# Feed-forward of a six-stage block: the convolution's first tap in PSUM, and the next batch's projections at other tiles

## The chip, the cores and the metric

One core of one Trainium2 chip. The metric is device time of one execution in microseconds; the kernel before takes 2843.12 us, the median of three runs (2841.62 to 2844.32). Names of engines: PE is TensorE's matmuls and PEld its weight loads, DVE is VectorE, ACT is ScalarE, POOL is GpSimd, SP is SyncE, which issues the transfers.

## The reference, cut to what matters

Six residual stages with a layer norm behind each, over 4 batches of 1024 tokens of 512 features: attention in causal windows (a), attention over 64 context rows (b), a gated low-rank layer (c), flow attention (d), context attention (e) and a quantised feed-forward with a convolution (f). The change is in (f):

```python
h = bit_linear(x, w1)                    # x rounded to 8 bits per token, w1 to {-1, 0, 1}; 512 -> 2048
h = depthwise_conv1d(h.transpose(0, 2, 1), conv_w, conv_b)   # three taps along the tokens
h = jax.nn.silu(h.transpose(0, 2, 1))
x = _layernorm(x + bit_linear(h, w2))    # 2048 -> 512; h rounded by its own largest value per token
```

## The kernel before, in words

All engines walk one list of steps, written out by `schedule(b)` for each batch (L132 on). Each engine takes from a step what is its own part, in the order of the list, and waits on semaphores; so the position of a step in the list sets its place in every engine's queue.

The feed-forward runs over 4 quarters of 256 tokens (s), each with 16 tiles of 128 hidden features (m); tile n = 16 s + m is one step `f_hidden`. For a tile TensorE makes the hidden values (4 matmuls, L818) in a bank of a ring of three (`dve_ring`, banks 3 to 5). VectorE scales them by the tokens' units into `f_g` (L1359, 258 columns: one token more at each side). ScalarE makes two taps of the convolution: the middle one with the bias into `f_a` (L1017) and the first one into `f_z` (L1019). VectorE adds the last tap into `f_a` (L1119, one tile later in its queue), GpSimd adds `f_z` (L1423), and ScalarE takes the silu of two tiles at a time into `f_y` (L875).

When a quarter's 16 tiles are through, its second half of work runs beside the next quarter's tiles, at offsets from the tile that follows the quarter: `f_absmax` twice (L1371, VectorE, the maximum over half of the hidden tiles; the second time also over both, L1375), `f_abs` (two transposes on TensorE, L826, then VectorE's chain to the scale), `f_scale` (the scale spread over partitions, L832, copied by ScalarE, L1025), `f_times` (8 multiplications, L456, on GpSimd, for the last quarter on VectorE), `f_quant` (4 roundings on ScalarE, L1032), `f_part` (for each of the two token tiles t and each k of 4: four matmuls with w2, L845, the first k with a constant matmul ahead, L842, accumulated in bank 6 + t), `f_out` (residual L1397 and statistics on VectorE, rstd on GpSimd) and `f_norm`. For the last quarter this comes after the tiles.

Among the tiles stand also: the end of stage (e) for the second half of the tokens (`e_turn`, `e_out`, L792, L798, layer norm from L1332), `f_round` and `f_turn` (rounding of the second half's x, L1338 to L1347, and its transposes, L806, copied by ScalarE, L1005, with `f_unit`, L809 and L1007), without which tile 16 can't start; and, but for the last batch, work of the next batch: 12 projections of stage (a) (`next`: 4 f32 matmuls, two passes each, L467 or L473, and a ScalarE copy) and transposes of its x (`ahead`, L511, copied at L888). All that ScalarE empties goes through `act_ring`, banks 0 to 2.

The next batch's first scores wait for all `f_out` of this one (`a_begin`).

Of the kernel before, what the change touches and what calls it, by code (L numbers as in the profile page):

```python
# [131 lines left out]
def schedule(b):  # L132
# [72 lines left out]
    steps.append(("f_turn", 0))  # L205

    at = {}
    for s in range(NSUB):
        last = s == NSUB - 1
        later = [(-4, ("f_absmax", s, 0)), (4, ("f_absmax", s, 1)), (6, ("f_abs", s)), (8, ("f_scale", s)),  # L210
                 (30, ("f_out", s, 0)), (31, ("f_out", s, 1)), (33, ("f_norm", s, 0)), (34, ("f_norm", s, 1))]
        later += [(8 if last else 8 + 2 * i, ("f_times", s, i)) for i in range(M // 2)]
        later += [(11 + 4 * k, ("f_quant", s, k)) for k in range(4)]
        later += [(16 + 4 * k + t, ("f_part", s, t, k)) for k in range(4) for t in range(2)]
        for offset, step in later:
            at.setdefault(M * (s + 1) + offset, []).append(step)
    for n, step in ((1, ("e_turn", 1)), (1, ("e_out", 1, 0)), (3, ("e_out", 1, 1)), (5, ("f_round", 1))):
        at.setdefault(n, []).append(step)
    if b < B - 1:
        for n, step in zip((1, 3, 5, 6, 10, 13, 19, 25, 31, 35, 41, 47), FIRST_PROJECTIONS):  # L220
            at.setdefault(n, []).append(("next", step))
        for n, t in ((7, 4), (7, 5), (8, 6), (8, 7)):
            at.setdefault(n, []).append(("ahead", t))
    at.setdefault(7, []).append(("f_turn", 1))
    for n in range(NSUB * M):
        steps += [("f_hidden", *divmod(n, M))] + at.pop(n, [])
# [133 lines left out]
def sequence(nc, dram, sb, banks, sems):  # L360
# [3 lines left out]
    now = [0]  # L364
# [21 lines left out]
    def ring_of(name):  # L386
        for ring in (dve_ring, turn_ring, turn_act_ring, a_ring):
            if ring.holds(name):
                return ring
        return act_ring  # L390

# [27 lines left out]
    def query_ring(n):  # L419
        return act_ring if n < Q_SLOTS else a_ring  # L420
# [37 lines left out]
    with nc.Block() as block:  # L458

        @block.tensor  # L460
        def _(pe):
# [26 lines left out]

            for now[0], step in order:
                kind, *arg = step  # L490
                if kind == "a_begin":
# [3 lines left out]
                elif kind == "a_end":  # L495
                    for ring in (a_ring, turn_ring, turn_act_ring):
                        ring.drained(pe)
                elif kind == "transpose":
                    stage, t = arg
                    normed(pe, stage - 1, t + 1)  # L500
                    bank = act_ring.claim(pe, step)
                    for c in range(C):
                        last = nc.tensor.transpose(bank[:, heads(c)], x[:, t, heads(c)], ident[:])  # L503
                    last.then_inc(act_ring.filled, 1)
                elif kind == "ahead":
# [1230 lines left out]
```

## Time and profile before

| | before |
|---|---|
| median of three runs | 2843.12 us |
| the profiled execution | 2844.8 us, of which the span is 2842.7 us |
| busy in the span: PE, DVE, ACT, POOL | 2391.8, 1667.9, 1208.3, 719.7 us |
| mean granted TensorE clock | 0.942 |

The span runs from the first to the last instruction on the chip; what is left of an execution's time lies around it. Busy time of an engine is the sum of its instructions; idle time stands with the instruction that ended it and, after an arrow, what released it. A granted clock of 1.00 is TensorE's full speed of 2.4 GHz, 0.50 is 1.2 GHz. An instruction's printed time overlaps by some tenths of a microsecond with the next one's on the same engine, so rates are better read from starts.

### The profile page before, as it was taken

How to read it: one execution, taken by the hardware profiler on the slowest of the kernel's cores; microseconds unless marked ns; L12 is line 12 of the kernel's file. 1: busy time of each engine (PE TensorE's matmuls, PEld its weight loads, DVE VectorE, ACT ScalarE, POOL GpSimd, SP SyncE). 2: the span in 40 equal slices, each digit the busy share in tenths (PEclk: the TensorE clock that was granted, in tenths of full speed). 3: DMA queues.
4: the chain of work that ended last, by engine and by line, in shares of the span. 5: the costliest groups of instructions: out<-in, count | busy, mean ns of one | idle time of the engine just before them, and what ended most of it. 6: DMA issues, size and time to landing. Idle time of an engine off the chain costs nothing.

```text
span 2842.7 us, 36165 instructions
## 1 busy us (share of the span) xinstructions
PE 2391.8 (84%) x12664; PEld 1303.0 (46%) x12680; DVE 1667.9 (59%) x3068; ACT 1208.3 (43%) x2782; POOL 719.7 (25%) x1001
## 2 busy tenths in 40 slices
PE   4979999977688999997778899997877899999666
PEld 2555544434355544354336554443434655445232
DVE  2374643467866462556877655165786746434697
ACT  5473312237566322125757441212675733122274
POOL 0002131035600232013630113102471021310365
PEclk9999999988899999998989999999889999999777
DMA  6101010010030100010020010101003010100000
GB/s 245 45 2 53 21 41 30 1 45 1 23 103 10 63 29 15 30 45 1 8 85 34 18 57 27 45 0 45 1 8 117 2 53 22 41 0 1 0 1 30
DMA packets 58984, 99.37 MB, mean 35 GB/s; under 512 B 13364, under 2 KB 13748, under 8 KB 58296
## 3 DMA queue, kind: packets, MB, share of 16 engines
q1 hardware_dynamic: 58808, 97.06, 10.1%
q8 instruction: 106, 1.74, 0.2%
q14 instruction: 70, 0.57, 0.1%
HBM read 88.66 MB, written 8.39 MB: 34 GB/s over the span
## 4 chain that ended last, share of the span: by engine, by line
PE 60%; DVE 26%; issue 5%; ACT 5%; POOL 2%; DVEq 0%; POOLq 0%; ACTq 0%
PE psum L473 20%; PE psum L467 16%; DVE neg_max L1112 6%; PE psum L560 3%; DVE f_am L1371 3%; PE psum L544 3%; DVE f_a L1119 2%; PE psum L610 2%; DVE f_g L1359 2%; DVE turned L1134 2%; ACT xT L885 1%; DVE bn L1062 1%; PE psum L752 1%; PE psum L818 1%; PE psum L845 1%
## 5 line engine op out<-in xcount | busy, mean ns | idle before, releaser
L467 PE MATMUL psum<-xT,weights 128*128 128x512 f32 x1152 | 513.0, 599 | 9.2 <-ACT xT L885 6.0
L467 PEld LDWEIGHTS psum<-xT,weights 128*128 128x128 f32 x1152 | 217.9, 193 | 269.4 <-issue 260.7
L473 PE MATMUL psum<-weights,mixed 128*128 128x512 f32 x768 | 337.4, 595 | 3.1 <-DVE mixed L1315 3.1
L864 ACT ACTIVATE prob<-psum,neg_max 128x128 f32<-128x128 f32 (+3 forms) x512 | 265.3, 543 | 96.6 <-DVE neg_max L1112 96.6
L473 PE MATMUL psum<-weights,xT 128*128 128x512 f32 x640 | 289.2, 596 | 2.7 <-DVE recip L1272 1.9
L1112 DVE TENSOR_REDUCE neg_max<-psum 128x1 f32<-128x128 f32 (+3 forms) x512 | 211.2, 484 | 101.5 <-PE psum L553 72.1
L1414 POOL TENSOR_SCALAR var<-stats 128x1 f32<-128x1 f32 x192 | 64.9, 338 | 794.4 <-DVE stats L1063 794.4
L1423 POOL TENSOR_TENSOR f_a<-f_a,f_z 128x256 f32<-128x256 f32 x256 | 192.5, 757 | 227.6 <-DVE f_a L1119 225.9
L560 PE MATMUL psum<-ident,prob 128*128 128x128 f32 x1280 | 168.2, 274 | 83.2 <-DVE turned L1134 83.2
L473 PEld LDWEIGHTS psum<-weights,mixed 128*128 128x128 f32 x768 | 143.0, 190 | 180.2 <-issue 172.9
L1093 DVE TENSOR_TENSOR x<-psum,x 128x512 f32<-128x512 f32 x128 | 88.4, 690 | 219.8 <-PE psum L473 157.5
L1017 ACT ACTIVATE f_a<-f_g,conv_b,conv_w 128x256 f32<-128x256 f32 x256 | 152.8, 597 | 150.0 <-DVE f_g L1359 149.9
L818 PE MATMUL psum<-f_xqT,w 128*128 128x258 bf16 x1024 | 165.0, 307 | 40.0 <-DVE f_g L1359 34.8
L1119 DVE SCALAR_TENSOR_TENSOR f_a<-f_g,conv_w,f_a 128x256 f32<-128x256 f32 x256 | 175.7, 686 | 25.4 <-ACT f_a L1017 24.9
L560 PEld LDWEIGHTS psum<-ident,prob 128*128 128x128 f32 x1280 | 139.9, 141 | 105.9 <-ACT prob L864 98.3
L473 PEld LDWEIGHTS psum<-weights,xT 128*128 128x128 f32 x640 | 117.9, 191 | 143.5 <-issue 143.3
L885 ACT COPY xT<-psum 128x512 f32<-128x512 f32 x128 | 66.1, 600 | 268.1 <-PE psum L503 268.1
L1134 DVE COPY turned<-psum 128x512 f32<-128x512 f32 x160 | 110.1, 688 | 99.7 <-PE psum L560 99.7
L1444 POOL COPY a_spread<-a_rcp 128x512 f32<-128x512 f32 x32 | 19.7, 615 | 575.1 <-DVE a_rcp L1139 575.1
L818 PEld LDWEIGHTS psum<-f_xqT,w 128*128 128x128 fp8e4 x1024 | 106.5, 108 | 124.3 <-DVE f_g L1359 48.1
L1068 DVE TENSOR_SCALAR x<-x,stats,rstd 128x512 f32<-128x512 f32 x192 | 128.1, 667 | 50.8 <-POOL rstd L1416 50.8
L1359 DVE TENSOR_TENSOR f_g<-psum,f_unit 128x258 f32<-128x258 f32 x256 | 107.2, 419 | 80.2 <-PE psum L818 80.1
(248 smaller groups left out, 3983.9 us busy)
## 6 DMA issues: line engine op xcount, KB each, us to landing
mixed<-in_x SPq DMA_DIRECT2D x8, 1024.0 KB, 8.1
x<-in_x SPq DMA_DIRECT2D x8, 1024.0 KB, 8.3
out<-x SPq DMA_DIRECT2D x16, 512.0 KB, 2.8
w1f<-in_w SPq DMA_DIRECT2D x4, 1024.0 KB, 8.0
w2f<-in_w SPq DMA_DIRECT2D x4, 1024.0 KB, 15.3
weights<-in_a_k SPq DMA_DIRECT2D x4, 1024.0 KB, 10.3
weights<-in_a_q SPq DMA_DIRECT2D x4, 1024.0 KB, 5.1
weights<-in_a_v SPq DMA_DIRECT2D x4, 1024.0 KB, 5.2
```

Source lines behind the costliest of these rows:

```text
L467: last = mm(bank[:, 0:n], weights[weight][:, c, heads(g)], rhs(c), start=(c == 0), stop=(c == C - 1))
L473: last = mm(bank, lhsT(c), weights[weight][:, c, :], start=(c == 0), stop=(stop and c == C - 1))
L560: last = nc.tensor.transpose(bank[:, heads(k)], sb["prob"][:, (G * i + j) % PROB_SLOTS, heads(k)], ident[:])
L818: last = mm(bank[:, 0:SUB + 2], sb["w1"][:, c, heads(m)], sb["f_xqT"][:, c, SUB * s:SUB * s + SUB + 2], start=(c == 0), stop=(c == C - 1))
L864: last = run(sb["prob"][:, slot, o:o + keys], bank[:, o:o + keys], ACT.Exp, bias=sb["neg_max"][:, n, qc, j:j + 1], accum_out=sb["a_sum"][: ...
L1017: run(sb["f_a"][:, i, :], g[:, 1:SUB + 1], ACT.Identity, scale=sb["conv_w"][:, m, 1:2], bias=sb["conv_b"][:, m:m + 1]).then_inc(q["f_tap_d ...
L1068: v.tensor_scalar(x[:, t, :], x[:, t, :], sb["stats"][:, t, 0:1], sb["rstd"][:, t:t + 1], ALU.subtract, ALU.mult).then_inc(counter("x_norm ...
L1112: last = v.tensor_reduce(sb["neg_max"][:, n, qc, j:j + 1], bank[:, o:o + P * (qc + 1)], AX.X, ALU.max, negate=True)
L1119: v.scalar_tensor_tensor(sb["f_a"][:, i, :], sb["f_g"][:, i, 2:SUB + 2], sb["conv_w"][:, m, 2:3], sb["f_a"][:, i, :], ALU.mult, ALU.add).t ...
L1134: v.tensor_copy(dst, turn_ring.take(dve, step)[:, 0:dst.shape[1]]).then_inc(turn_ring.freed, 1)
L1359: v.tensor_tensor(sb["f_g"][:, n % DEPTH, :], bank[:, 0:SUB + 2], sb["f_unit"][:, SUB * s:SUB * s + SUB + 2], ALU.mult).then_inc(dve_ring. ...
L1423: g_.tensor_tensor(a, a, sb["f_z"][:, n % DEPTH, :], ALU.add).then_inc(q["f_conv_done"], 1)
```

## The change

- ScalarE's first tap is written to one of two PSUM banks (1 and 2, by turns) and comes ahead of the middle tap, which now goes to `f_z`. VectorE's last tap reads the bank and writes `f_a`. ScalarE waits, from the third tile on, until the last tap two tiles earlier has read the bank.
- While the feed-forward runs (`f_begin` to the next batch's `a_end`), all that ScalarE empties goes through `f_ring`, banks 0 and 7, instead of `act_ring`.
- The output tiles of the feed-forward all use bank 6, but the very last of a batch, which uses bank 7. The second tile's matmuls of a quarter stand behind the first tile's `f_out`; only in the last quarter both go side by side.
- `f_turn` of the second half is cut into five steps, at tiles 8 to 12, with an `ahead` beside each of tiles 8 to 11. `f_abs` and `f_scale` move one tile earlier.
- The next batch's projections move from behind tiles 1, 3, 5, 6, 10, 13, 19, 25, 31, 35, 41, 47 to 1, 3, 5, 6, 14, 21, 30, 37, 46, 53, 62, 69 (69 stands behind the last tile), and stand first among the steps behind their tile.

```diff
+    steps += [("f_turn", 0, t) for t in range(WT)] + [("f_unit", 0)]
...
-        later = [(-4, ("f_absmax", s, 0)), (4, ("f_absmax", s, 1)), (6, ("f_abs", s)), (8, ("f_scale", s)),
-                 (30, ("f_out", s, 0)), (31, ("f_out", s, 1)), (33, ("f_norm", s, 0)), (34, ("f_norm", s, 1))]
+        later = [(-4, ("f_absmax", s, 0)), (4, ("f_absmax", s, 1)), (5, ("f_abs", s)), (7, ("f_scale", s))]
         later += [(8 if last else 8 + 2 * i, ("f_times", s, i)) for i in range(M // 2)]
         later += [(11 + 4 * k, ("f_quant", s, k)) for k in range(4)]
-        later += [(16 + 4 * k + t, ("f_part", s, t, k)) for k in range(4) for t in range(2)]
+        later += [(15 + 4 * k, ("f_part", s, 0, k)) for k in range(4)]
+        later += [(16 + 4 * k if last else 29 + k // 2, ("f_part", s, 1, k)) for k in range(4)]
+        later += [(28, ("f_out", s, 0)), (31, ("f_out", s, 1)), (31, ("f_norm", s, 0)), (33, ("f_norm", s, 1))]
         for offset, step in later:
             at.setdefault(M * (s + 1) + offset, []).append(step)
...
+    for t in range(WT):
+        at.setdefault(8 + t, []).append(("f_turn", 1, t))
+    at.setdefault(8 + WT, []).append(("f_unit", 1))
     if b < B - 1:
-        for n, step in zip((1, 3, 5, 6, 10, 13, 19, 25, 31, 35, 41, 47), FIRST_PROJECTIONS):
-            at.setdefault(n, []).append(("next", step))
-        for n, t in ((7, 4), (7, 5), (8, 6), (8, 7)):
-            at.setdefault(n, []).append(("ahead", t))
-    at.setdefault(7, []).append(("f_turn", 1))
+        for t in range(WT, T):
+            at.setdefault(4 + t, []).append(("ahead", t))
+        for n, step in zip((1, 3, 5, 6, 14, 21, 30, 37, 46, 53, 62, 69), FIRST_PROJECTIONS):
+            at.setdefault(n, []).insert(0, ("next", step))
...
+    f_ring = Ring(nc, now, [banks[0], banks[7]], q["f_ring_filled"], q["f_ring_freed"])
+    first_taps = banks[1:3]
+    def f_out_bank(t):
+        return banks[7 if t == T - 1 else 6]
...
-                    bank = banks[6 + t]
+                    bank = f_out_bank(2 * s + t)
                     if k == 0:
-                        if s > 0:
-                            pe.wait_ge(q["f_out_taken"], at("f_out_taken", 2 * s - 1 + t))
+                        if 2 * s + t == T - 1:
+                            f_ring.drained(pe)
+                        elif s + t > 0:
+                            pe.wait_ge(q["f_out_taken"], at("f_out_taken", 2 * s + t))
...
-                    run(sb["f_a"][:, i, :], g[:, 1:SUB + 1], ACT.Identity, scale=sb["conv_w"][:, m, 1:2],
+                    if n >= 2:
+                        act.wait_ge(q["f_tap2_done"], at("f_tap2_done", n - 1))
+                    run(first_taps[n % 2][:, 0:SUB], g[:, 0:SUB], ACT.Copy, scale=sb["conv_w"][:, m, 0:1])\
+                        .then_inc(q["f_tap_done"], 1)
+                    run(sb["f_z"][:, i, :], g[:, 1:SUB + 1], ACT.Identity, scale=sb["conv_w"][:, m, 1:2],
                         bias=sb["conv_b"][:, m:m + 1]).then_inc(q["f_tap_done"], 1)
-                    run(sb["f_z"][:, i, :], g[:, 0:SUB], ACT.Copy, scale=sb["conv_w"][:, m, 0:1]).then_inc(q["f_tap_done"], 1)
...
                 v.scalar_tensor_tensor(sb["f_a"][:, i, :], sb["f_g"][:, i, 2:SUB + 2], sb["conv_w"][:, m, 2:3],
-                                       sb["f_a"][:, i, :], ALU.mult, ALU.add).then_inc(q["f_tap2_done"], 1)
+                                       first_taps[n % 2][:, 0:SUB], ALU.mult, ALU.add)\
+                    .then_inc(q["f_tap2_done"], 1)
```

## Rows read from the trace of the kernel before

**Rows 1.** Busy time by stretch, first and last loop: us, then each engine, clock, DMA.

```profile
606.90:755.00 148.10, 112.01 (x477) 59.71 (x476) 116.77 (x198) 98.01 (x191) 80.42 (x98) 0.87 0.01 4
...
2669.70:2806.20 136.50, 79.50 (x365) 42.73 (x364) 118.90 (x198) 89.52 (x175) 80.70 (x98) 0.71 0.01 5
```

**Rows 2.** VectorE's lines, first feed-forward: busy us, mean ns | idle before, releaser.

```profile
L1119 DVE SCALAR_TENSOR_TENSOR f_a<-f_g,conv_w,f_a 128x256 f32<-128x256 f32 x64 | 43.3, 677 | 6.8 <-ACT f_a L1017 6.6
L1371 DVE TENSOR_REDUCE f_am<-f_y 128x256 f32<-128x2048 f32 x8 | 29.4, 3678 | 0.4 <-ACT f_y L875 0.4
L1359 DVE TENSOR_TENSOR f_g<-psum,f_unit 128x258 f32<-128x258 f32 x64 | 26.8, 419 | 23.5 <-PE psum L818 23.5
```

**Rows 3.** Single lines over the span: ns minimum/median/maximum, first and last start.

```profile
L1359 DVE TENSOR_TENSOR f_g<-psum,f_unit x256: 402/420/431, 606.9 to 2805.8; 128x258 f32<-128x258 f32 x128
L1119 DVE SCALAR_TENSOR_TENSOR f_a<-f_g,conv_w,f_a x256: 452/604/1344, 608.0 to 2808.1; 128x256 f32<-128x256 f32 x128
L1019 ACT ACTIVATE f_z<-f_g,conv_w x256: 493/496/508, 607.9 to 2806.7; 128x256 f32<-128x256 f32 x128
L1025 ACT COPY f_s2b<-psum x16: 347/352/373, 672.8 to 2820.1; 128x256 f32<-128x256 f32 x16
```

**Rows 4.** ScalarE's timeline over two tiles: start us, us, instruction.

```profile
655.27 0.59 ACT L1017 ACTIVATE f_a<-f_g,conv_b,conv_w 128x256 f32<-128x256 f32 x1
...
657.05 0.62 ACT L875 ACTIVATE f_y<-f_a 128x512 f32<-128x512 f32 x1
657.58 0.59 ACT L1017 ACTIVATE f_a<-f_g,conv_b,conv_w 128x256 f32<-128x256 f32 x1
```

**Rows 5.** VectorE's timeline, first batch; in brackets idle before and releaser.

```profile
641.80 0.43 DVE L1359 TENSOR_TENSOR f_g<-psum,f_unit 128x258 f32<-128x258 f32 x1 [6.25 <-PE psum L818]
...
649.33 3.67 DVE L1371 TENSOR_REDUCE f_am<-f_y 128x256 f32<-128x2048 f32 x1
...
677.89 0.43 DVE L1359 TENSOR_TENSOR f_g<-psum,f_unit 128x258 f32<-128x258 f32 x1 [4.74 <-PE psum L818]
...
681.20 3.71 DVE L1371 TENSOR_REDUCE f_am<-f_y 128x256 f32<-128x2048 f32 x1
...
747.47 3.70 DVE L1371 TENSOR_REDUCE f_am<-f_y 128x256 f32<-128x2048 f32 x1
```

**Rows 6.** TensorE's timeline, first batch, tiles 8 to 26.

```profile
635.66 0.38 PE L806 MATMUL psum<-ident,f_xq 128*128 128x128 bf16 x4 [2.77 <-ACT a_k L891]
...
657.23 3.60 PE L473 MATMUL psum<-weights,xT 128*128 128x512 f32 x8
660.66 1.48 PE L818 MATMUL psum<-f_xqT,w 128*128 128x258 bf16 x12
666.21 0.69 PE L826 MATMUL psum<-ident,f_am 128*128 128x128 f32 x2 [4.06 <-DVE f_am L1375]
...
672.04 5.37 PE L467 MATMUL psum<-xT,weights 128*128 128x512 f32 x8
```

**Rows 7.** TensorE's timeline, first batch, tile 1.

```profile
609.77 3.78 PE L798 MATMUL psum<-ctx_rows,e_pT 128*128 128x512 f32 x4 [1.31 <-ACT e_pT L999]
613.34 4.01 PE L467 MATMUL psum<-xT,weights 128*128 128x512 f32 x8
```

**Rows 8.** ScalarE's timeline, first batch, the four f_turn copies of the second half.

```profile
637.79 2.06 ACT L1005 COPY f_xqT<-psum 128x512 bf16<-128x512 bf16 x4
```

**Rows 9.** TensorE's and VectorE's timeline, end of the first batch.

```profile
753.76 0.61 PE L842 MATMUL psum<-col_sum,off 128*128 128x512 f16 x1 [5.43 <-DVE x L1397]
...
774.17 0.75 DVE L1397 SCALAR_TENSOR_TENSOR x<-psum,f_uh,x 128x512 f32<-128x512 f32 x1
...
774.97 0.39 PE L842 MATMUL psum<-col_sum,off 128*128 128x512 f16 x1 [2.29 <-DVE x L1397]
...
776.78 6.21 PE L845 MATMUL psum<-w,f_hq 128*128 128x512 fp8e4 x28
...
784.55 1.15 PE L544 MATMUL psum<-a_k,a_q 32*128 32x128 f32 x16 [1.56 <-DVE x L1397]
```

More of the change, by code:

```diff
@@ L386, in ring_of @@
     def ring_of(name):
-        for ring in (dve_ring, turn_ring, turn_act_ring, a_ring):
+        for ring in (dve_ring, turn_ring, turn_act_ring, a_ring, f_ring):
             if ring.holds(name):
@@ L405, in xT_ready @@
         elif now[0] > 0:
-            eng.wait_ge(act_ring.freed, act_ring.names[now[0] - 1, ("ahead", t)] + 1)
+            ring = f_ring if (now[0] - 1, ("ahead", t)) in f_ring.names else act_ring
+            eng.wait_ge(ring.freed, ring.names[now[0] - 1, ("ahead", t)] + 1)
     def weight_ready(eng, name):
@@ L500, in _ @@
                     normed(pe, stage - 1, t + 1)
[L501 removed]
+                    bank = act_banks().claim(pe, step)
                     for c in range(C):
                         last = nc.tensor.transpose(bank[:, heads(c)], x[:, t, heads(c)], ident[:])
[L504 removed]
+                    last.then_inc(act_banks().filled, 1)
                 elif kind == "ahead":
@@ L768, in _ @@
                     xT_ready(pe, 4, WT * w + WT - 1)
-                    bank = act_ring.claim(pe, step)
+                    bank = act_banks().claim(pe, step)
                     for c in range(C // 2):
@@ L800, in _ @@
                 elif kind == "f_turn":
-                    w, = arg
-                    for t in range(WT):
-                        pe.wait_ge(q["f_xq_ready"], at("f_xq_ready", WT * w + t + 1))
-                        bank = act_ring.claim(pe, ("f_turn", WT * w + t)).bitcast(BF16)
-                        for c in range(C):
-                            last = nc.tensor.transpose(bank[:, heads(c)], sb["f_xq"][:, WT * w + t, heads(c)], sb["ident16"][:])
-                        last.then_inc(act_ring.filled, 1)
+                    w, t = arg
+                    pe.wait_ge(q["f_xq_ready"], at("f_xq_ready", WT * w + t + 1))
+                    bank = act_banks().claim(pe, step).bitcast(BF16)
+                    for c in range(C):
+                        last = nc.tensor.transpose(bank[:, heads(c)], sb["f_xq"][:, WT * w + t, heads(c)], sb["ident16"][:])
+                    last.then_inc(act_banks().filled, 1)
+                elif kind == "f_unit":
+                    w, = arg
                     pe.wait_ge(q["f_diag_ready"], at("f_diag_ready", WT * (w + 1)))
-                    mm(act_ring.claim(pe, ("f_unit", w)), ones[:], sb["f_diag"][:, w].rearrange("p a n -> p (a n)"),
-                       start=True, stop=True).then_inc(act_ring.filled, 1)
+                    mm(act_banks().claim(pe, step), ones[:], sb["f_diag"][:, w].rearrange("p a n -> p (a n)"),
+                       start=True, stop=True).then_inc(act_banks().filled, 1)
                 elif kind == "f_hidden":
@@ L895, in _ @@
                 elif kind == "a_value":
-                    copy(sb["a_v"][:, arg[0], :], act_ring.take(act, step)).then_inc(act_ring.freed, 1)
+                    copy(sb["a_v"][:, arg[0], :], act_banks().take(act, step)).then_inc(act_banks().freed, 1)
                 elif kind == "a_score":
@@ L915, in _ @@
                     for g in range(C):
-                        bank = act_ring.take(act, ("b_key", g))
+                        bank = act_banks().take(act, ("b_key", g))
                         for j in range(G):
@@ L980, in _ @@
                     w, g = arg
-                    bank = act_ring.take(act, ("d_sink", w, g))
+                    bank = act_banks().take(act, ("d_sink", w, g))
                     n = C * w + g
@@ L998, in _ @@
                     w, = arg
[L999 removed]
+                    copy(sb["e_pT"][:], act_banks().take(act, step)).then_inc(act_banks().freed, 1)
                 elif kind == "f_turn":
[L1001 to L1008 removed]
+                    w, t = arg
+                    bank = act_banks().take(act, step).bitcast(BF16)
+                    o = 1 + P * (WT * w + t)
+                    copy(sb["f_xqT"][:, :, o:o + P], bank[:, 0:D].rearrange("p (c n) -> p c n", c=C)).then_inc(act_banks().freed, 1)
+                elif kind == "f_unit":
+                    w, = arg
+                    copy(sb["f_unit"][:, 1 + D * w:1 + D * w + D], act_banks().take(act, step)).then_inc(act_banks().freed, 1)
                 elif kind == "f_hidden":
@@ L1024, in _ @@
                 elif kind == "f_scale":
-                    copy(sb["f_s2b"][:], act_ring.take(act, step)[:, 0:SUB]).then_inc(act_ring.freed, 1)
+                    copy(sb["f_s2b"][:], act_banks().take(act, step)[:, 0:SUB]).then_inc(act_banks().freed, 1)
                 elif kind == "f_quant":
```

126 lines of the change are left out of this document (65 added, 61 removed).

## The prediction

> **What bounds the kernel now.** I read the page first, then the sums over stretches, then VectorE's lines and the timelines of the feed-forward. The change touches only the feed-forward, so only its time counts: from the first f_hidden tile to the last, 148.1 us in the first batch and 136.5 us in the last, which has no projections of a next batch to carry [rows 1]. In the first loop no engine is full: TensorE 112.0, VectorE 116.8, ScalarE 98.0, GpSimd 80.4 of 148.1 us. So it is bound by waits between engines that run in a written order, and I had to replay that order.
>
> VectorE has three large groups there [rows 2]: the last tap (43.3 us in 64), the quarter maximum f_am (29.4 in 8) and f_g (26.8 in 64). It idles 23.5 us ahead of f_g, waiting for TensorE, and only 6.8 us ahead of the tap, waiting for ScalarE.
>
> The tap is where the first part of the change acts. It reads two SBUF tensors, and its duration runs from 452 to 1344 ns; f_g, which reads one PSUM and one SBUF operand of nearly the same length, stays at 402 to 431 ns in all 256 cases, whatever GpSimd does [rows 3]. So a tap with one PSUM operand should take about its own minimum.
>
> But ScalarE is close behind. Two tiles cost it two pairs of taps and a silu: 657.58 - 655.27 = 2.31 us, without a gap [rows 4], 1.16 us per tile. VectorE's f_g and an undisturbed tap take some 0.42 + 0.46 = 0.88 us of busy time. VectorE can be only a tile or so ahead of ScalarE, since the tap of tile n follows f_g of n + 1 and needs ScalarE's tap of n. So in plain stretches a faster tap buys nothing; it pays next to a maximum, where VectorE is the one that is late.
>
> Where VectorE waits for TensorE [rows 5]: 6.25 us at tile 8 and 4.74 us at tile 26. The first stands behind the second half's f_turn and f_unit in TensorE's queue, which wait for banks that ScalarE frees (2.77 us for one [rows 6]); the second behind the projection of tile 25, 5.37 us long, issued just ahead of f_hidden of 26 [rows 6].
>
> **The change part by part, first batch.** The marks are the starts of f_am over the first half of each quarter, at 649.33 us for the first, 681.20 for the second and 747.47 for the fourth [rows 5].
>
> *The tap.* 64 taps at 43.3 us become 64 x 0.46 = 29.4 us: 13.9 us less VectorE time. By the plain-stretch argument perhaps half of it reaches the end. Bounds: the minimum of 0.452 us and today's mean of 0.677 us; f_g's row lies next to the minimum, so I take 0.46.
>
> *ScalarE's first tap goes to PSUM and comes first.* Today's f_z, same function, operands and SBUF source, takes 0.496 us, and the f_s2b copy of as many elements out of PSUM 0.352 us [rows 3]. I keep 0.496, the nearer row; the other end would take 0.14 us from each tile, 64 x 0.14 = 9 us of ScalarE, of which perhaps half counts. The new wait of this tap, for the last tap two tiles earlier, costs nothing: VectorE has run that tap ahead of the f_g that ScalarE waits for anyway. The Trainium skill (ScalarE: Activation LUTs, "Step-by-step: what each stage is for") says that ScalarE writes to PSUM faster than to SBUF; no row here has such a write, and by it the time would lie towards that end, some 4 us a batch lower.
>
> *Tiles 0 to 8.* The first projection now stands ahead of e_turn and e_out at tile 1. Today e_out starts at 609.77 and the projection at 613.34 [rows 7]. At the rate of the e_out passes (3.78 us for four, 0.94 each) the projection's eight would take 7.6 us, at their own rate of today 4.0 us. VectorE's layer norms behind e_out come later by that, less what they wait for today and less two slow taps (0.4 each): +1.5 to +3.4 us by tile 6, I take +2.5.
>
> *Tiles 8 to 12.* f_hidden 8 is no longer behind f_turn and f_unit, so the 6.25 us go. What is late next is ScalarE: each of the four tiles now carries an f_turn copy and an ahead copy, 2.06 / 4 = 0.52 us each [rows 8], through a ring of two banks instead of three: 1.16 + 1.04 = 2.2 us a tile, 8.8 us, and about 1.3 to get there. From the tap ahead of tile 8 to the first f_am that is 10.1 instead of 13.9 us: -3.8. With the start: first f_am -1.3, and -0.4 for the taps between: -1.7.
>
> *Tiles 12 to 28.* The projections stand now at 14, 21, 30, 37, 46, 53, 62 and 69, within the tiles that TensorE can reach while VectorE runs f_am (3.7 us against 3.6 us for a projection [rows 6]). That takes away the 4.74 us at tile 26. f_abs comes a tile earlier, so its two transposes (0.69 us [rows 6]) are covered by one tile of VectorE's work, not two; 0.1 to 0.3 us each. Tap savings of about 0.4 us near f_am and f_abs, less what ScalarE holds back: second f_am mark -7.0.
>
> *Tiles 28 to 60.* Here the tap gains about 1 us a half quarter, and the output costs: both tiles of a quarter now use bank 6, one after the other. The second tile's 17 matmuls are bunched behind the first's f_out, with a projection between, ahead of f_hidden 47 and 63: nine matmuls at 0.22 (6.21 / 28 [rows 9]), f_hidden at 1.48 / 3 = 0.5, the projection at 3.6 [rows 6], eight more matmuls, f_hidden, or 2.0 + 0.5 + 3.6 + 1.8 + 0.5 = 8.4 us, less some 0.5 in which neighbours overlap: 7.9 us of TensorE against some 5.7 us on VectorE (the rest of f_out, f_am, two tiles). So VectorE waits some 2 us there, twice. Third and fourth mark: -9.3 and -10.0, with one f_out (1.6 us) already done ahead of each. At the last f_am and the f_times that follow: -10.7.
>
> *The tail.* Today TensorE does the third quarter's output while VectorE runs the last maximum; after the f_times only the fourth's is left: f_out at 774.17, TensorE from 774.97 to 782.99, the next batch's scores at 784.55 [rows 9], 10.4 us. Now the second tile of the third quarter waits for that f_out too: 17 more matmuls (0.222 us each, 3.8 us) and one more hand-over of 0.8 us between TensorE and VectorE, less overlap: +3.3 to +4.6. TensorE idles some 5 us ahead of it; after such a wait its first constant matmul took 0.61 instead of 0.39 us [rows 9], which may add 1 to 3 us. I take +5.2.
>
> The sum for a batch with projections is -10.7 + 5.2 = -5.5 us, three of them -16.5. The last batch has no projection to delay its start and no stall at 26; replayed alike it comes to -10.4 at the f_times, +5 in the tail, about -5.5. Together -22 us. The profiled execution took 2844.8 us, 2.1 us more than its span of 2842.7, and 1.7 us more than the median of 2843.12; from the median the forecast is 2843.1 - 22 = 2821 us.
>
> **Rivals.**
> *VectorE is the bound and gets all of its saving.* For it: VectorE is the busiest engine in three of four quarters; taps next to f_am are the slow ones. Against it: ScalarE's gapless rows [rows 4]. Then a batch gains 13.9 + 6.25 + 4.74 - 2.5 - 5.2 = 17.2 us, the last one about 12: -64 us, 2779 us. ScalarE's faster PSUM write would push the same way.
>
> *One output bank loses more than the rest gains (slower).* Place: the bunched matmuls at tiles 45 to 48 and 61 to 63 and the tail. It decides when TensorE's bunch exceeds what VectorE has to do by 4 to 5 us instead of 2, three times a batch, and the start costs its full 3.4 us: 3 x 2.5 + 1 + 2 more per batch than taken, -5.5 + 10.5 = +5, times 4: 2863 us. For it: TensorE's slow spells after idling (mean granted share 0.87 in the first loop, 0.71 in the last [rows 1]), which make 7.9 us longer. Against it: the projections fill the idle spells that bring these on. The Trainium skill (Perfetto Trace Analysis, "Matmuls") advises to let independent groups of matmuls rotate through different banks, so that the emptying of one overlaps the next; the change goes the other way for the output, and this rival is what that rule would give here.
>
> *The tap is no faster with a PSUM operand.* Against it: 256 f_g rows within 29 ns. Then half of the 13.9 us comes back in each batch, 28 us: 2849 us.
>
> *Gains and losses cancel*, each of my two large terms (-10.7, +5.2) being off by half the other: 2838 to 2849 us.
>
> **How the numbers follow.** Forecast 0.50 (its own range 2805 to 2837), all of VectorE's saving 0.24, one bank 0.12, tap no faster 0.04, cancelling 0.10. What a measurement can tell from no change is about 0.2%, 5.7 us. Faster: 0.50 + 0.24 + 0.02 = 0.76; same: 0.09; slower: 0.12 + 0.03 = 0.15. The range of 8 in 10 takes in the forecast, most of the first rival and the cancelling case: 2782 to 2848 us.
>
> **What would show it.** In VectorE's lines the tap at 0.45 to 0.48 us with no long cases; if its mean stays above 0.6 the first step is wrong. In the timeline no wait at tiles 8 and 26, but e_out's layer norm 3 to 5 us later, and waits of some 2 us for f_hidden 47 and 63. In the tail, f_out of the fifth output tile some 10 us earlier against the batch's first f_g, and the step from there to the next scores about 15 instead of 10.4 us. ScalarE's pair of tiles at 2.3 us, or 2.0 us if its PSUM write is cheap. The prediction is wrong if the loops shorten by the whole tap saving, or if the tail does not lengthen.

## The result and the profile after

The changed kernel takes 2833.46 us (median; 2828.11 to 2836.56), the kernel before, run beside it, 2843.24 us (2838.91 to 2844.32): 0.9968 of its time, with a 95% interval of 0.9957 to 0.9978. That is 9.8 us faster, where 22 were forecast. The profiled execution took 2834.36 us with a span of 2832.2 us, 10.5 us less than before.

The page of the kernel after, its head and first part: VectorE lost most busy time (1667.9 us before, 1604.2 after), GpSimd 14.6 us.

```profile
span 2832.2 us, 36204 instructions
PE 2389.5 (84%) x12680; PEld 1299.9 (46%) x12680; DVE 1604.2 (57%) x3068; ACT 1199.9 (42%) x2782; POOL 705.1 (25%) x1001
```

Single lines of the kernel after over the span (ns minimum/median/maximum), as in [rows 3]: VectorE's last tap, then ScalarE's two taps.

```profile
L1149 DVE SCALAR_TENSOR_TENSOR f_a<-f_g,conv_w,psum x256: 458/473/488, 607.6 to 2793.1; 128x256 f32<-128x256 f32 x128
L1046 ACT ACTIVATE psum<-f_g,conv_w x256: 453/462/486, 607.0 to 2791.0; 128x256 f32<-128x256 f32 x128
L1048 ACT ACTIVATE f_z<-f_g,conv_b,conv_w x256: 583/587/601, 607.4 to 2791.4; 128x256 f32<-128x256 f32 x128
```

The tap was 452 to 1344 ns; it is now 458 to 488, so the long cases are gone. ScalarE's tap into PSUM has a median of 462 ns where a tap of the same form into SBUF had 496: 0.03 us less, not 0.14.

VectorE's lines in the first feed-forward after, as in [rows 2] (busy us, mean ns | idle before, releaser).

```profile
L1149 DVE SCALAR_TENSOR_TENSOR f_a<-f_g,conv_w,psum 128x256 f32<-128x256 f32 x64 | 30.4, 474 | 11.9 <-ACT psum L1046 11.1
L1402 DVE TENSOR_REDUCE f_am<-f_y 128x256 f32<-128x2048 f32 x8 | 29.6, 3698 | 0.4 <-ACT f_y L897 0.4
L1390 DVE TENSOR_TENSOR f_g<-psum,f_unit 128x258 f32<-128x258 f32 x64 | 26.8, 419 | 21.9 <-PE psum L838 21.8
```

The tap went from 43.3 to 30.4 us, but VectorE now waits 11.9 us for ScalarE ahead of it, where it was 6.8, and still 21.9 us for TensorE ahead of f_g, where it was 23.5.

VectorE's timeline of the kernel after, first batch, as in [rows 5] (start us, us, instruction; in brackets idle before and releaser).

```profile
606.48 0.43 DVE L1390 TENSOR_TENSOR f_g<-psum,f_unit 128x258 f32<-128x258 f32 x1 [5.35 <-PE psum L838]
614.58 0.75 DVE L1363 SCALAR_TENSOR_TENSOR x<-psum,e_r,x 128x512 f32<-128x512 f32 x1 [6.52 <-PE psum L817]
...
638.43 0.43 DVE L1390 TENSOR_TENSOR f_g<-psum,f_unit 128x258 f32<-128x258 f32 x1 [1.24 <-PE psum L838]
641.69 0.43 DVE L1390 TENSOR_TENSOR f_g<-psum,f_unit 128x258 f32<-128x258 f32 x1 [2.45 <-PE psum L838]
...
646.17 3.70 DVE L1402 TENSOR_REDUCE f_am<-f_y 128x256 f32<-128x2048 f32 x1
...
658.53 3.65 DVE L1402 TENSOR_REDUCE f_am<-f_y 128x256 f32<-128x2048 f32 x1
...
711.86 0.43 DVE L1390 TENSOR_TENSOR f_g<-psum,f_unit 128x258 f32<-128x258 f32 x1 [3.98 <-PE psum L838]
...
745.63 0.43 DVE L1390 TENSOR_TENSOR f_g<-psum,f_unit 128x258 f32<-128x258 f32 x1 [3.99 <-PE psum L838]
```

The waits of 6.25 us at tile 8 and 4.74 us at tile 26 are gone; tiles 9 and 10 (638.43 and 641.69) now wait 1.24 and 2.45 us for TensorE instead. e_out's result comes 8.1 us after the first f_g, where it was 5.0. The waits at tiles 47 (711.86) and 63 (745.63) are new, 4.0 us each.

I read the marks of all four batches from the same timeline, each counted from the first f_g of its batch, and took the difference to the kernel before:

| mark | batch 1 | batch 2 | batch 3 | batch 4 |
|---|---|---|---|---|
| first f_am | -2.7 | -2.7 | -1.0 | -4.6 |
| first f_am of the second quarter | -8.3 | -8.3 | -6.7 | -5.5 |
| first f_am of the third quarter | -10.8 | -10.8 | -9.1 | -6.6 |
| first f_am of the fourth quarter | -10.5 | -10.5 | -8.9 | -9.8 |
| fifth f_out, after the f_times | -9.6 | -9.6 | -8.0 | -12.1 |
| next batch's scores, or the end | -2.6 | -2.5 | -1.0 | -6.3 |

Up to the f_times the loops gain 39.3 us in all. Between the fifth f_out and the next scores they give back 7.0, 7.1, 7.0 and 5.8 us. What is left is 12.4 us; the stages outside the feed-forward, which the change does not touch, came out some 2 us longer, and the span 10.5 us shorter.

Timeline of TensorE and VectorE after, end of the first batch, as in [rows 9].

```profile
764.17 0.75 DVE L1428 SCALAR_TENSOR_TENSOR x<-psum,f_uh,x 128x512 f32<-128x512 f32 x1
764.98 0.61 PE L864 MATMUL psum<-col_sum,off 128*128 128x512 f16 x1 [4.36 <-DVE x L1428]
765.37 6.28 PE L867 MATMUL psum<-w,f_hq 128*128 128x512 fp8e4 x16
771.69 0.75 DVE L1428 SCALAR_TENSOR_TENSOR x<-psum,f_uh,x 128x512 f32<-128x512 f32 x1 [5.82 <-PE psum L867]
772.50 0.39 PE L864 MATMUL psum<-col_sum,off 128*128 128x512 f16 x1 [0.85 <-DVE x L1428]
...
773.80 6.21 PE L867 MATMUL psum<-w,f_hq 128*128 128x512 fp8e4 x28
781.57 1.15 PE L563 MATMUL psum<-a_k,a_q 32*128 32x128 f32 x16 [1.56 <-DVE x L1428]
```

From the fifth f_out (764.17) to the next scores (781.57) it is 17.4 us; before it was 784.55 - 774.17 = 10.4. The new part is a block of 17 matmuls that waits for that f_out (764.98 to 771.65), and a hand-over of 0.8 us behind it. In the block sixteen matmuls take 6.28 us, 0.39 each; in the next one 28 take 6.21, 0.22 each. The sums over the two stretches (us, then busy time and count of TensorE, weight load, VectorE, ScalarE and GpSimd; granted clock, DMA share, GB/s) say why:

```profile
757.09:770.75 13.66, 8.70 (x20) 3.18 (x21) 6.96 (x14) 4.96 (x5) 0.79 (x2) 0.50 0.00 0
770.75:781.60 10.85, 8.44 (x42) 3.47 (x40) 4.92 (x10) 0.00 (x0) 1.52 (x4) 1.00 0.13 48
```

The granted clock was 0.50, its lower level of 1.2 GHz, nearly to the end of the block, and 1.00 (2.4 GHz) after it.

### The profile page after: what moved, and what is told of

The parts are those of the page before. It is cut to its first block, busy times and chain, and to the rows that moved or that the text cites. A ratio compares the mean times of both kernels' runs of the same rounds, so it can differ in the third digit from the quotient of the medians.

```text
span 2832.2 us, 36204 instructions
## 1 busy us (share of the span) xinstructions
PE 2389.5 (84%) x12680; PEld 1299.9 (46%) x12680; DVE 1604.2 (57%) x3068; ACT 1199.9 (42%) x2782; POOL 705.1 (25%) x1001
## 3 DMA queue, kind: packets, MB, share of 16 engines
q1 hardware_dynamic: 58808, 97.06, 10.4%
## 4 chain that ended last, share of the span: by engine, by line
PE 61%; DVE 23%; ACT 7%; issue 4%; POOL 2%; DVEq 0%; ACTq 0%; POOLq 0%
PE psum L487 20%; PE psum L481 16%; DVE neg_max L1142 6%; PE psum L867 3%; PE psum L579 3%; PE psum L563 3%; DVE f_am L1402 2%; ACT f_z L1048 2%; PE psum L629 2%; ACT psum L1046 2%; DVE turned L1165 2%; ACT xT L913 1%; PE psum L771 1%; DVE bn L1092 1%; PE psum L649 1%
## 5 line engine op out<-in xcount | busy, mean ns | idle before, releaser
L1454 POOL TENSOR_TENSOR f_a<-f_a,f_z 128x256 f32<-128x256 f32 x256 | 184.1, 727 | 203.3 <-ACT psum L1046 144.1
L1046 ACT ACTIVATE psum<-f_g,conv_w 128x256 f32<-128x256 f32 x256 | 119.4, 466 | 156.2 <-DVE f_g L1390 156.2
L867 PE MATMUL psum<-w,f_hq 128*128 128x512 fp8e4 x512 | 154.4, 451 | 19.9 <-ACT f_hq L1062 19.9
L1048 ACT ACTIVATE f_z<-f_g,conv_b,conv_w 128x256 f32<-128x256 f32 x256 | 150.3, 587 | 0.0
## 6 DMA issues: line engine op xcount, KB each, us to landing
weights<-in_a_k SPq DMA_DIRECT2D x4, 1024.0 KB, 10.2
```

What stands on the lines that cost most here:

```text
L867: last = mm(bank, sb["f_hq"][:, s % 2, m, heads(t)], sb["w2"][:, m, :], start=False, stop=(m == M - 1))
L1046: run(first_taps[n % 2][:, 0:SUB], g[:, 0:SUB], ACT.Copy, scale=sb["conv_w"][:, m, 0:1])\
L1048: run(sb["f_z"][:, i, :], g[:, 1:SUB + 1], ACT.Identity, scale=sb["conv_w"][:, m, 1:2], bias=sb["conv_b"][:, m:m + 1]).then_inc(q["f_tap_d ...
L1454: g_.tensor_tensor(a, a, sb["f_z"][:, n % DEPTH, :], ALU.add).then_inc(q["f_conv_done"], 1)
```

## The experiments

Each was timed in five rounds beside the kernel before. Times are medians; 2833.46 us is the changed kernel's. In an edit, - marks a line of the changed kernel, + the run's, and ... lines that are left out. The kernel before itself took 2842.74 us beside the first three runs and start late, and 2841.65 beside the others, where it took 2843.24 beside the changed kernel: a difference to the changed kernel is uncertain by as much, 0.5 to 1.6 us.

**Tail bank.** My theory A: the loss is in the tail, because the third quarter's second output tile shares bank 6 with the first. Here that tile alone goes to bank 1, which the convolution has left after its last tap.

```
-        return banks[7 if t == T - 1 else 6]
+        return banks[{T - 1: 7, T - 3: 1}.get(t, 6)]
...
+        elif 2 * s + t == T - 3:
+            pe.wait_ge(q["f_tap2_done"], at("f_tap2_done", NSUB * M))
-            pe.wait_ge(q["f_out_taken"], at("f_out_taken", 2 * s + t))
+            pe.wait_ge(q["f_out_taken"], at("f_out_taken", 5 if 2 * s + t == T - 2 else 2 * s + t))
```

> The changed kernel, but the second output tile of the third quarter uses bank 1, free once the last of the 64 last taps has read it, so that it no longer waits for the first tile's f_out. Theory A (the missing gain is in the tail: that wait puts 17 matmuls and a hand-over on the path, and a slow spell of TensorE on top): the step from the fifth f_out to the next scores falls from 17.4 to some 10.4 us, the marks ahead of it stay, 7 us in each of 4 batches: 2833 - 27 = 2806 us. Theory B (most of the tail's excess is TensorE's granted clock after idling, which comes back wherever the matmuls stand): about 3.5 us a batch, 2819 us. Theory C (the tail is bound by ScalarE's last roundings): no change, 2833 us.

Measured: 2806.54 us (2803.76 to 2809.79), 0.9876 (0.9860 to 0.9891). TensorE's timeline of this kernel, end of the first batch:

```profile
763.41 0.63 PE L866 MATMUL psum<-col_sum,off 128*128 128x512 f16 x1
763.84 4.84 PE L869 MATMUL psum<-w,f_hq 128*128 128x512 fp8e4 x16
768.51 0.38 PE L866 MATMUL psum<-col_sum,off 128*128 128x512 f16 x1
...
769.81 6.21 PE L869 MATMUL psum<-w,f_hq 128*128 128x512 fp8e4 x28
777.58 1.15 PE L563 MATMUL psum<-a_k,a_q 32*128 32x128 f32 x16 [1.56 <-DVE x L1430]
```

The block now follows the matmuls ahead of it without a bracket (no wait), and the sixth f_out is off the path: from the fifth f_out to the scores it is 10.4 us again, as before the change. The tail is shorter by 7.0, 7.0, 7.5 and 7.4 us. Ahead of it the marks of the first three batches are 1.1 to 1.8 us earlier, nearly all of it by the first f_am, which the edit does not reach (the clock, below). So this one shared bank costs the change 27 us by the medians, as theory A had it. The Trainium skill (Perfetto Trace Analysis, "Matmuls") advises to let independent groups of matmuls rotate through different banks, so that the emptying of one overlaps the next; this run agrees at this place, with these 27 us.

**Warm tail.** Twelve matmuls more, into the idle bank 2, keep TensorE at work in the gap ahead of the tail. They add work, so a gain can only come from the clock.

```
+                    if (s, t, k) == (NSUB - 2, 0, 3):
+                        pe.wait_ge(q["f_tap2_done"], at("f_tap2_done", NSUB * M))
+                        for _ in range(12):
+                            mm(banks[2], sb["off16"][:], sb["col_sum"][:], start=True, stop=True)
```

> The changed kernel with 12 more matmuls into a bank that nobody reads, right behind the third quarter's first output tile, so that TensorE is busy in the some 5 us ahead of the wait for f_out. Theory A: the 17 matmuls behind the wait took 6.7 us instead of 3.8 because TensorE's clock was granted at half; kept busy they take 4 us: 2.5 to 3 us a batch, 2822 us. Theory B (all of the tail's excess is the clock): 5 to 6 us a batch, 2811 us. Theory C (the clock is not the matter, the order is): 2833 us.

Measured: 2826.87 us (2818.53 to 2828.58), 0.9944 (0.9931 to 0.9958); the tail is shorter by 2.8, 2.9, 2.8 and 2.7 us. TensorE's timeline of this kernel at the same place:

```profile
762.97 4.18 PE L873 MATMUL psum<-col_sum,off 128*128 128x512 f16 x12
767.53 0.39 PE L864 MATMUL psum<-col_sum,off 128*128 128x512 f16 x1 [0.38 <-DVE x L1432]
767.76 3.62 PE L867 MATMUL psum<-w,f_hq 128*128 128x512 fp8e4 x16
772.22 0.39 PE L864 MATMUL psum<-col_sum,off 128*128 128x512 f16 x1 [0.85 <-DVE x L1432]
```

The sixteen matmuls take 3.62 us, not 6.28, and the granted clock from 767.5 to 772.0 is 1.00. So of the 7.0 us, 2.8 are the clock; the rest is 17 matmuls at full clock (3.9) and a hand-over (0.8), less 0.5 in what follows. By the medians the run gains 6.6 us, not the 11.2 of its four tails: in this profile the stages outside the feed-forward came out 6.8 us longer, 3.7 of them ahead of the first feed-forward, where the edit cannot act. Whether the added work costs something of the remaining 3 us is not shown.

**Tap in SBUF.** All as changed, but ScalarE's first tap goes to SBUF, and VectorE's last tap reads two SBUF tensors again.

```
-                    run(first_taps[n % 2][:, 0:SUB], g[:, 0:SUB], ACT.Copy, ...
+                    run(sb["f_a"][:, i, :], g[:, 0:SUB], ACT.Copy, ...
...
-                                       first_taps[n % 2][:, 0:SUB], ALU.mult, ALU.add)
+                                       sb["f_a"][:, i, :], ALU.mult, ALU.add)
```

> The changed kernel with ScalarE's first tap in SBUF, in place in f_a, as before; banks, order and places as changed. Theory A (VectorE's faster last tap is worth half of what it saves, since ScalarE bounds the plain stretches): the tap's mean returns from 0.475 to about 0.68 us, 13 us of VectorE a batch, of which 6 to 7 count: 2833 + 26 = 2859 us. Theory B (VectorE bounds the loop): all of it, 2833 + 54 = 2887 us. Theory C (ScalarE or the order bounds everywhere, and the projections' places bring the gain): 2833 to 2840 us.

Measured: 2865.76 us (2865.09 to 2870.94), 1.0090 (1.0076 to 1.0104). The tap's line in this kernel:

```profile
L1149 DVE SCALAR_TENSOR_TENSOR f_a<-f_g,conv_w,f_a x256: 468/860/1458, 607.7 to 2824.3; 128x256 f32<-128x256 f32 x128
```

Its sum is 193.6 us against 121.6, 18.0 us a batch; its mean is 0.756 us, above the 0.68 expected, and so is the time. At the fifth f_out the batches are later by 7.6, 7.5, 5.9 and 10.5 us, 7.9 on average, 0.44 of the 18.0. (The third batch's loop began at a granted clock of 1.00, the changed kernel's at 0.53, so its 5.9 is low.) Over the plain stretch from the first f_am to the next it is 0.6 us or less, though the eight taps there take 2.0 to 2.4 us more. That is theory A: a slow tap counts mostly where VectorE is already late, and some half of it reaches the f_times. The edit also slows ScalarE's tap, from 0.466 to 0.501 us, 2.2 us a batch; by what ScalarE lightened shows (below), some 1 us of the 7.9 may be that.

**Old places.** The projections stand at the tiles of the kernel before, and behind f_hidden within the tile; the tap stays in PSUM.

```
-        for n, step in zip((1, 3, 5, 6, 14, 21, 30, 37, 46, 53, 62, 69), FIRST_PROJECTIONS):
-            at.setdefault(n, []).insert(0, ("next", step))
+        for n, step in zip((1, 3, 5, 6, 10, 13, 19, 25, 31, 35, 41, 47), FIRST_PROJECTIONS):
+            at.setdefault(n, []).append(("next", step))
```

> The changed kernel with the twelve projections at the tiles of before (1, 3, 5, 6, 10, 13, 19, 25, 31, 35, 41, 47, behind the other steps); banks, tap and output order as changed. What the places alone are worth. Theory A (the places take away the wait at tile 26, but cost at tile 1 and through the bunch at tiles 47 and 63, and nearly cancel): the wait at 26 comes back with 4 to 5 us, the start is 2 to 4 us earlier and the waits at 47 and 63 shrink, within 5 us of the changed kernel: 2826 to 2838 us. Theory B (the places beside the maxima bring most of the loop's gain): 5 us or more a batch, 2848 us or more.

Measured: 2845.95 us (2841.58 to 2850.92), 1.0014 (1.0005 to 1.0023), 12.5 us above the changed kernel. By the marks it is 4.3, 2.1, 2.3 and -0.2 us, 8.5 in all, at the next scores. This lies between the two expectations and nearer to B, so I had put the worth of the places too low. VectorE's timeline of this kernel, first batch, shows two waits, at tile 11 and at tile 26:

```profile
649.12 0.43 DVE L1390 TENSOR_TENSOR f_g<-psum,f_unit 128x258 f32<-128x258 f32 x1 [5.42 <-PE psum L838]
...
678.64 0.43 DVE L1390 TENSOR_TENSOR f_g<-psum,f_unit 128x258 f32<-128x258 f32 x1 [3.46 <-PE psum L838]
```

The one at tile 26 returns. At tile 11 VectorE waited 2.19 us in the kernel before and 1.56 in the changed one, so the old places cost something in the new order that they did not cost in the old. The waits at 47 and 63 are gone, and one of 3.84 us stands at tile 48. Only the first batch compares at a like clock: its loop began at 0.50 here and at 0.52 in the changed kernel, the second and third at 1.00 and 0.75 here and at 0.50 and 0.53 there. The first is the one with 4.3 us, and three times that is some 13, near the 12.5 of the medians.

**Start late.** The first two projections stand behind e_turn and e_out at their tiles, as before the change; the others stay.

```
-            at.setdefault(n, []).insert(0, ("next", step))
+            at.setdefault(n, []).insert(len(at.get(n, [])) if n < 4 else 0, ("next", step))
```

> The changed kernel with the projections of tiles 1 and 3 behind e_turn and e_out again, as before the change; all others as changed. Theory A (the projection ahead of e_out delays the second half's layer norm by 3 us, of which 1.2 to 2.7 last): e_out's layer norm some 3 us earlier, the first f_am 1.2 to 2.7 us earlier, three batches: 2833 - 6 = 2827 us. Theory B (ScalarE's copies at tiles 8 to 11 set the first f_am anyway): 2833 us.

Measured: 2821.75 us (2821.11 to 2826.77), 0.9934 (0.9921 to 0.9946), 11.7 us below the changed kernel. VectorE's timeline of this kernel, first batch:

```profile
609.27 0.43 DVE L1390 TENSOR_TENSOR f_g<-psum,f_unit 128x258 f32<-128x258 f32 x1 [5.35 <-PE psum L838]
...
614.32 0.75 DVE L1363 SCALAR_TENSOR_TENSOR x<-psum,e_r,x 128x512 f32<-128x512 f32 x1 [3.47 <-PE psum L817]
...
646.80 3.70 DVE L1402 TENSOR_REDUCE f_am<-f_y 128x256 f32<-128x2048 f32 x1
```

e_out is back at 5.05 us behind the first f_g, and the first f_am comes 37.5 us behind it, not 39.7. That is -2.2 us; in the next two batches it is -4.2 and -4.0, and the first f_am comes at 35.6. The granted clock tells them apart. The sums over the first 4 us of the first and third batch's loop in this kernel:

```profile
609.30:613.30 4.00, 2.64 (x10) 1.60 (x9) 1.22 (x3) 2.36 (x5) 0.72 (x1) 0.50 0.00 0
1976.00:1980.00 4.00, 1.81 (x10) 1.08 (x9) 1.25 (x3) 2.36 (x5) 0.72 (x1) 1.00 0.00 2
```

At the clock's lower level the edit gives 39.7 - 37.5 = 2.2 us. At full clock I compare with the tail bank's third batch, which has the changed kernel's order up to there and whose loop starts at 1.00: 37.9 - 35.6 = 2.3. So the projection ahead of e_out costs 2.2 to 2.3 us a batch; the other 2 us in two batches are a clock that came back sooner. Whether the edit brings that about, or chance, stays open; a third batch that begins at 1.00 also came without the edit (tail bank, warm tail, tap in SBUF).

**Bunch.** The projections of tiles 46 and 62 move to 41 and 57, away from the places where the second output tile's matmuls come in a row.

```
-        for n, step in zip((1, 3, 5, 6, 14, 21, 30, 37, 46, 53, 62, 69), FIRST_PROJECTIONS):
+        for n, step in zip((1, 3, 5, 6, 14, 21, 30, 37, 41, 53, 57, 69), FIRST_PROJECTIONS):
```

> The changed kernel with the projections of tiles 46 and 62 at 41 and 57, so that they no longer stand between the second output tile's matmuls. Theory A (a projection within the bunch makes VectorE wait 4.0 us for f_hidden 47 and 63): these waits fall below 1 us, some 1 to 2 us each come back at tiles 42 to 44 and 58 to 60: 4 us a batch, 2821 us. Theory B (the bunch itself, which waits for f_out, is what holds f_hidden 47 and 63, or the wait only moves to where the projection goes): 2833 us.

Measured: 2820.75 us (2815.09 to 2824.03), 0.9927 (0.9914 to 0.9939), 12.7 us below the changed kernel, the time of theory A. The batches with projections are 4.1, 4.3 and 7.3 us earlier at the fifth f_out and 5.4, 5.6 and 7.9 at the next scores. Of the third batch's 7.3, 0.9 were there at the first f_am, and between the two f_am of the third quarter it gained 3.5 us where its neighbours gained 1.2: there its granted clock was 1.00, and 0.78 in the second batch's same stretch. The waits at tiles 47 and 63 are gone, and in the first two batches one of 1.9 us stands at tile 48 instead (not at 42 to 44), as VectorE's timeline of this kernel shows for the first; TensorE's follows:

```profile
716.94 0.43 DVE L1390 TENSOR_TENSOR f_g<-psum,f_unit 128x258 f32<-128x258 f32 x1 [1.89 <-PE psum L838]
```

```profile
705.78 0.39 PE L864 MATMUL psum<-col_sum,off 128*128 128x512 f16 x1 [1.85 <-DVE x L1428]
706.01 1.89 PE L867 MATMUL psum<-w,f_hq 128*128 128x512 fp8e4 x8
```

TensorE's clock differs here too. These eight matmuls, the first half of the second output tile, take 1.89 us behind an idle spell of 1.85 us, at a granted clock of 1.00 from 704.0 to 708.5; in the changed kernel they take 3.35 us behind one of 2.90, at 0.58 (the rows stand in the next section). So some 1.5 us of the 4.0 us wait at tile 47 are TensorE's slower rate there, and what the projection's place is worth without it this run does not separate.

**ScalarE lightened.** ScalarE's middle tap computes only 128 of 256 columns from the batch's seventh tile on, so part of the convolution is left out; TensorE's and VectorE's orders stay. It asks which engine holds the plain stretches.

```
+                    z = SUB if n < DEPTH else P
-                    run(sb["f_z"][:, i, :], g[:, 1:SUB + 1], ACT.Identity, ...
+                    run(sb["f_z"][:, i, 0:z], g[:, 1:z + 1], ACT.Identity, ...
```

> The changed kernel with ScalarE's middle tap over 128 of 256 columns from the seventh tile on (part of the convolution is left out), 58 times about 0.1 us less ScalarE work a batch. Theory A (ScalarE sets the pace of the plain stretches): the eight tiles from the first f_am to the second shorten by 0.8 us (12.4 to 11.6), a batch by 3 to 5 us, 2833 - 16 = 2817 us. Theory B (VectorE or TensorE set it): no change, 2833 us.

Measured: 2823.25 us (2817.79 to 2823.95), 0.9929 (0.9916 to 0.9943), 10.2 us below the changed kernel. VectorE's timeline of this kernel, the first two f_am:

```profile
649.19 3.69 DVE L1403 TENSOR_REDUCE f_am<-f_y 128x256 f32<-128x2048 f32 x1
660.89 3.65 DVE L1403 TENSOR_REDUCE f_am<-f_y 128x256 f32<-128x2048 f32 x1
```

They lie 11.70 us apart; in the changed kernel it is 658.53 - 646.17 = 12.36. At the fifth f_out a batch has gained 3.1 to 3.2 us (5.4 in the third, 1.4 of it by the first f_am). So ScalarE does hold plain stretches, as theory A had it, but softly: eight tiles with 0.107 us less of it (0.587 to 0.480 us per middle tap) gave 0.66 of 0.86 us, and all 58 of a batch, 6.2 us less, gave 3.2.

**All three.** Tail bank, late start and unbunched projections together, since each removes a cost of its own.

```
-        for n, step in zip((1, 3, 5, 6, 14, 21, 30, 37, 46, 53, 62, 69), FIRST_PROJECTIONS):
-            at.setdefault(n, []).insert(0, ("next", step))
+        for n, step in zip((1, 3, 5, 6, 14, 21, 30, 37, 41, 53, 57, 69), FIRST_PROJECTIONS):
+            at.setdefault(n, []).insert(len(at.get(n, [])) if n < 4 else 0, ("next", step))
...
+        return banks[{T - 1: 7, T - 3: 1}.get(t, 6)]
... (the waits of the tail bank)
```

> The three changes that the readings point to, together: the third quarter's second output tile in bank 1, the first two projections behind e_turn and e_out, and the projections of 46 and 62 at 41 and 57. If they act in different stretches the gains add: 2806.5 - 11.5 - 12 = 2783 us, or 2795 us if moving the two projections gives nothing.

Measured: 2775.49 us (2774.35 to 2776.86), 0.9769 (0.9755 to 0.9782): 58 us faster than the changed kernel and 66 faster than the kernel before beside it. The single gains are 26.9, 11.7 and 12.7 us, 51.3 in all, so there are some 7 us more. TensorE's timeline of this kernel, end of the first batch, and the sums over that stretch, show a small part of them:

```profile
752.56 0.38 PE L866 MATMUL psum<-col_sum,off 128*128 128x512 f16 x1
752.78 3.62 PE L869 MATMUL psum<-w,f_hq 128*128 128x512 fp8e4 x16
```

```profile
748.00:767.00 19.00, 14.05 (x64) 6.17 (x64) 13.62 (x29) 6.42 (x7) 2.76 (x7) 1.00 0.07 28
```

The granted clock is 1.00 through the whole tail, and the sixteen matmuls take 3.62 us; with the tail bank alone they took 4.84. That makes the tail 9.9 us instead of 10.4 in the first two batches, 1 us in all. The rest is not in the feed-forward: by the marks at the next scores all three together are 55.5 us ahead of the changed kernel, the three single runs 33.0, 12.5 and 19.1, 64.6 in all. The other stages came out 2.5 us shorter than in the changed kernel's profile here, and 7.4, 5.1 and 8.9 us longer in the single runs'. So that the three edits help one another by 7 us is not shown.

## Why the prediction missed

The sign was right, and so were the kinds of cost and gain; the sizes of two costs were not. Of the forecast 22 us, 9.8 came. The step that failed most is the term for the tail, the next the waits at tiles 47 and 63. Both are work that TensorE does behind an idle spell, and I counted it at or near its full rate.

- *The tail, taken at +5.2 us (+5 in the last batch).* It is 7.0, 7.1, 7.0 and 5.8. The sum of 17 matmuls and a hand-over was near (3.9 + 0.8 less 0.5). The part for the clock was mis-sized: within the "1 to 3 us" I took some 1.2, and it is 2.8, as the warm tail shows. Over four batches this term misses by 26.9 - 20.6 = 6.3 us, about half of the 12 us that are missing. I also took the tail as given, and it was the largest single cost of the change, 27 us.
- *The waits at tiles 47 and 63, taken at some 2 us each.* They are 4.0. From the third to the fourth quarter's mark I forecast -9.3 to -10.0, and the kernel went from -10.8 to -10.5; from there to the f_times I forecast 0.7 us of gain and it lost 0.9. Moving the projections (bunch) removes about 4 us a batch. The step that failed is the sum for TensorE's bunch, 7.9 us: it took 9.8 (701.98 to 711.82), as TensorE's timeline of the kernel after shows, and 1.5 of the 1.9 us more are the first eight matmuls, which stand behind an idle spell of 2.90 us: 3.35 us, where the second eight took 1.89. The granted clock was 0.58 from 701.90 to 705.40 and 0.96 from there to 711.80. I had put this at nothing, and named it only under the rival of the one bank.

```profile
701.98 0.39 PE L864 MATMUL psum<-col_sum,off 128*128 128x512 f16 x1 [2.90 <-DVE x L1428]
702.21 3.35 PE L867 MATMUL psum<-w,f_hq 128*128 128x512 fp8e4 x8
...
709.49 1.89 PE L867 MATMUL psum<-w,f_hq 128*128 128x512 fp8e4 x8
711.22 0.60 PE L838 MATMUL psum<-f_xqT,w 128*128 128x258 bf16 x4
```

- *The start, taken at +2.5 us.* e_out came 3.1 us later, within the 3 to 5 I named, and undoing it moves the first f_am by 2.2 to 4.2 us. At a like clock the projection ahead of e_out costs 2.2 to 2.3 us. This step held.
- *Marks up to the third quarter: -1.7, -7.0, -9.3.* Measured -2.7, -8.3, -10.8 in the first batch, a little better each time. So at the f_times the first batch shows -9.6 against a forecast of -10.7 only because two errors partly cancel: more gain early, longer waits late.
- *Replaying one batch for three.* The third batch gained 1.6 us less than its neighbours, because its loop before the change was already 1.7 us shorter: first f_am at 40.7 instead of 42.4 us. I had not read it. The sums over the first 4 us of the first and third batch's loop before the change show the clock at 0.50 and at 1.00:

```profile
606.90:610.90 4.00, 2.69 (x10) 1.65 (x9) 1.24 (x3) 2.37 (x5) 0.73 (x1) 0.50 0.00 0
1984.00:1988.00 4.00, 1.86 (x10) 1.13 (x9) 1.25 (x3) 2.37 (x5) 0.73 (x1) 1.00 0.01 2
```

  In the third batch after the change the same stretch has 0.53:

```profile
1978.70:1982.70 4.00, 4.00 (x9) 1.86 (x8) 1.23 (x3) 1.89 (x4) 0.73 (x1) 0.53 0.01 2
```

  Up to the f_times all four batches come to -39.3 instead of -42.5 us; these 3.2 us are the second part of the miss. The first two batches fall short by 1.1 us each and the third by 2.7, 1.6 of it this one; the last, forecast at -10.4, gained 1.7 us more than that, which hides part of the shortfall.
- *The tap at 0.46 us, about half of it counting.* Measured 0.474 on average, no case above 0.488, and 0.44 of the added time reaching the f_times when the tap goes back to SBUF. This step held, and with it the fall of the rival in which VectorE is the bound: ScalarE's pair of tiles takes 2.30 us, as these rows of ScalarE's timeline of the kernel after show (656.75 - 654.45).

```profile
654.45 0.46 ACT L1046 ACTIVATE psum<-f_g,conv_w 128x256 f32<-128x256 f32 x1
...
656.75 0.46 ACT L1046 ACTIVATE psum<-f_g,conv_w 128x256 f32<-128x256 f32 x1
```

- *ScalarE's tap into PSUM.* Keeping 0.496 us was near (0.466 on average). The Trainium skill (ScalarE: Activation LUTs, "Step-by-step: what each stage is for") says that ScalarE writes to PSUM faster than to SBUF; the trace agrees in sign, with 0.03 us.
- *The rival of the one output bank.* Its place was right and its weight was not: the bank does lose 27 us and the bunch and the start some 12 each, but the tap and the placement gain more. By the marks the tap is worth 31.5 us (the sum of its four delays) and the places 8.5, less 26.9 for the tail, 13.1 us; the marks of the changed kernel give 12.4. That these agree is in part luck: each was undone alone, the tap and the places partly at another clock than the changed kernel's, and the cut of f_turn, the earlier f_abs and the ring of two banks have no run of their own.

What stays open: the 2 us by which the untouched stages came out longer. Over the ten profiles these stages take from 2137.7 to 2149.1 us in all, and the first feed-forward starts at 606.5 to 610.6 us, before any edit acts. So the marks of one profiled execution and the medians need not agree to better than some us, as with old places (8.5 and 12.5 us); two executions of the changed kernel differ by as much (2828.11 to 2836.56).

## What to carry to other kernels

When a buffer is taken from a stage, look for the place where that stage has nothing to hide behind, mostly its tail, and count the block there at the rate that rows show behind an idle spell, not at the engine's best rate. The same goes for a block in the middle of a stage that waits for another engine, as at tiles 47 and 63. Another owner's buffer may be idle by then, as the convolution's bank was here, and an edit of a few lines gave the loss back. ScalarE, nearly as full as the engine made faster, took about half of the gain here; a replay of one iteration should be held against the others before it is multiplied.

## What the runs showed of the hardware

VectorE's tap with two SBUF operands varies from 468 to 1458 ns (tap in SBUF), and with one of them in PSUM from 458 to 488 ns. Where no GpSimd instruction ran during it, the first took 468 to 491 ns in all 82 cases; in the 174 others its median was 895 ns. With one operand in PSUM it is 458 to 487 ns in the 161 cases in which GpSimd ran. The slow form also writes the tensor that it reads, so the runs do not separate the place of the operand from that. I had forecast the level, but not that the median with two SBUF operands would rise to 860 ns (it was 604) in the changed kernel's order.

The same seventeen matmuls took 6.7 us behind an idle spell of 4.36 us, at a granted clock of 0.50 nearly to their end, and 3.9 us when twelve useless ones had filled that spell: 4.2 us of added work saved 2.8 us in each batch's tail. Batches with the same work differ by when the clock returns: in the changed kernel's order the first f_am comes 39.7 us behind the first f_g where the clock was at its lower level for the next 4 us, and 37.9 where it was full (tail bank, third batch).
